# Moving score products and guard rows to other steps of a pipelined transformer block

## What was changed

The lists that place the uses are rewritten. Among the hidden tiles the second, third and further early groups come one place earlier: tile 0 now has S uses 0 and 1, tile 1 has 2 and 3, tile 2 has 4 and 5, tile 3 has 6 alone; from tile 4 on nothing moves. Among the attention steps, steps 1 and 2 have two S uses each in place of one, step 10 has one in place of two, and the last S use comes in step 18 in place of 19. The guard of query tile 2 moves from step 7 to step 5 and that of query tile 3 from step 21 to step 20. POOL's split of the maxima now stands one step ahead of the guard: step 4 in place of 5, and step 19 in place of 20. The number of instructions and what they compute stay as they were.

```diff
-FEED_AT = {0: S(0), 1: S(1, 2), 2: S(3, 4), 3: S(5, 6), 4: [("G", 0)] + S(7), 5: S(8, 9), 6: S(10), 7: S(11, 12), 8: S(13),
+FEED_AT = {0: S(0, 1), 1: S(2, 3), 2: S(4, 5), 3: S(6), 4: [("G", 0)] + S(7), 5: S(8, 9), 6: S(10), 7: S(11, 12), 8: S(13),
            9: S(14), 10: [("G", 1)] + S(15), 11: S(16), 12: S(17, 18), 13: S(19), 14: S(20, 21), 15: S(22, 23)}
 FEED_USES = [u for j in sorted(FEED_AT) for u in FEED_AT[j]]
-STEP_USES = {s: S(23 + s) for s in range(1, 10)}
-STEP_USES.update({s: S(24 + s) for s in range(11, 20)})
-STEP_USES.update({10: S(33, 34), 21: [("G", 3)]})
-STEP_USES[7].append(("G", 2))
+STEP_USES = {s: S(25 + s) for s in range(3, 19)}
+STEP_USES.update({1: S(24, 25), 2: S(26, 27), 20: [("G", 3)]})
+STEP_USES[5].append(("G", 2))
...
 GUARD_AT = {s: u[1] for s, us in STEP_USES.items() for u in us if u[0] == "G"}
-GUARD_SPLIT = {5: 2, 20: 3}
...
                 for s in range(STEPS):
-                    if s in GUARD_SPLIT:
-                        split_max(i, GUARD_SPLIT[s])
+                    if s + 1 in GUARD_AT:
+                        split_max(i, GUARD_AT[s + 1])
```

## What the kernel has to compute

```python
h = layernorm(x, gamma1, beta1)
Q, K, V = h @ Wq + bq, h @ Wk + bk, h @ Wv + bv      # 16 heads of 32
scores = jnp.where(causal, Q @ K^T / sqrt(32), -inf)
x1 = x + (softmax(scores) @ V) @ Wo + bo
h2 = layernorm(x1, gamma2, beta2)
x2 = x1 + gelu(h2 @ W1 + b1) @ W2 + b2
return x + gate * (x2 - x)
```

## Baseline

| | |
|---|---|
| median of 3 runs | 2751.83 us (2749.0 to 2752.1) |
| profiled execution | 2751.83 us, span 2750.1 us |
| mean granted TensorE clock | 0.974 |
| PE busy | 2637.8 us (96%) |
| DVE busy | 1933.0 us (70%) |
| ACT busy | 1405.5 us (51%) |
| POOL busy | 655.0 us (24%) |
| chain that ended last, by engine | PE 85%, DVE 8%, issue 2%, ACT 2% |

### Profiler output for the unedited kernel

One profiled execution on the slowest core, in us unless ns is written; L12 is line 12 of the kernel. 1 busy time (PEld: TensorE's weight loads), 2 busy tenths in 40 slices (PEclk: granted clock), 3 DMA queues, 4 the chain that ended last, 5 costly groups with the idle time before them and its releaser, 6 DMA issues.

```text
span 2750.1 us, 50562 instructions
## 1 busy us (share of the span) xinstructions
PE 2637.8 (96%) x19262; PEld 1430.4 (52%) x19262; DVE 1933.0 (70%) x4272; ACT 1405.5 (51%) x2339; POOL 655.0 (24%) x1310
## 2 busy tenths in 40 slices
PE   7858999999999999999999999999999999999989
PEld 5534554555555455555545555554555555455544
DVE  3575877768687776868777686877768687776852
ACT  3374462735546273554627355462735546273641
POOL 1232131322213132221313222131322213132220
PEclk9658999999999999999999999999999999999999
DMA  4412113031211203121130312113031211303000
GB/s 130 101 62 47 37 35 70 17 78 32 62 37 34 70 17 78 32 62 39 33 70 17 78 32 62 39 30 73 17 78 32 62 38 33 71 17 77 25 16 16
DMA packets 209537, 134.38 MB, mean 49 GB/s; under 512 B 86928, under 2 KB 179088, under 8 KB 208784
## 3 DMA queue, kind: packets, MB, share of 16 engines
q1 hardware_dynamic: 203616, 129.56, 18.9%
q10 hardware_dynamic: 5680, 1.60, 0.3%
HBM read 46.69 MB, written 16.78 MB: 23 GB/s over the span
## 4 chain that ended last, share of the span: by engine, by line
PE 85%; DVE 8%; issue 2%; ACT 2%; ACTq 1%; POOL 1%; SPq 0%; DMA 0%; POOLq 0%; DVEq 0%
PE dense L841 23%; PE dense L855 19%; PE score L806 17%; PE dense L868 5%; PE trans L756 4%; DVE score L1179 3%; PE value L928 3%; PE score L900 3%; DVE pt_lo L1059 2%; PE dense L737 2%; PE score L906 2%; PE trans L841 2%; PE trans L868 2%; PE value L930 1%; PE score L911 1%
## 5 line engine op out<-in xcount | busy, mean ns | idle before, releaser
L622 ACT ACTIVATE probs<-trans,small 128x512 f32<-128x512 f32 (+1 forms) x704 | 518.9, 739 | 364.7 <-PE trans L756 310.5
L1059 DVE TENSOR_TENSOR pt_lo<-probs,pt_hi 128x512 f16<-128x512 f32 (+1 forms) x704 | 490.0, 698 | 243.8 <-PE value L930 191.4
L855 PE MATMUL dense<-w_hi,g_all 128*128 128x512 f16 x2048 | 648.8, 379 | 2.5 <-DVE out_sb L1211 2.5
L499 POOL TENSOR_SCALAR_AFFINE_SELECT probs<-probs 128x128 f32<-128x128 f32 (+2 forms) x704 | 302.5, 430 | 1043.4 <-ACT probs L622 1041.1
L612 ACT ACTIVATE probs<-dense,b,small 128x512 f32<-128x512 f32 x240 | 186.7, 778 | 471.4 <-PE dense L841 471.2
L575 ACT ACTIVATE pt_hi<-probs 128x512 f16<-128x512 f32 (+1 forms) x704 | 409.7, 582 | 18.3 <-POOL probs L499 11.3
L855 PE MATMUL dense<-w_lo,g_all 128*128 128x512 f16 x1024 | 387.8, 379 | 0.0
L841 PE MATMUL dense<-h_hi,w_hi 128*128 128x512 f16 x960 | 364.6, 380 | 1.4 <-DVE h_lo L1046 1.4
L841 PE MATMUL dense<-h_lo,w_hi 128*128 128x512 f16 x960 | 364.4, 380 | 0.0
L841 PE MATMUL dense<-h_hi,w_lo 128*128 128x512 f16 x960 | 364.3, 380 | 0.0
L1179 DVE CUSTOM_DVE_ANT_0 score<-score,mask_wide 128x512 f32<-128x512 f32 (+1 forms) x512 | 318.1, 632 | 42.0 <-PE score L900 39.9
(11 more groups left out here) (188 smaller groups left out, 3956.8 us busy)
## 6 DMA issues: line engine op xcount, KB each, us to landing
stacks<-g_all SPq DMA_DIRECT2D x384, 128.0 KB, 2.4
xn<-in_x SPq DMA_DIRECT2D x64, 256.0 KB, 2.9
out<-out_sb SPq DMA_DIRECT2D x64, 256.0 KB, 2.0
base<-in_x SPq DMA_DIRECT2D x60, 256.0 KB, 2.9
g_all<-in_L_cond_W SPq DMA_DIRECT2D x4, 2048.0 KB, 8.9
stacks<-max_rows SPq DMA_DIRECT2D x128, 4.0 KB, 1.8
base<-in_x ACTq DMA_DIRECT2D x2, 512.0 KB, 5.2
stacks<-in_L_cond_Wq SPq DMA_DIRECT2D x1, 1024.0 KB, 8.2
```

The source lines that it names most:

```text
L499: pool.affine_select(out=own, in_=own, compare_op=ALU.is_ge, fill=0.0, base=0, pattern=[[0, heads], [1, P]], channel_multiplier=-1).then_i ...
L622: act.activation(probs[:, g % 3, 0:width], trans_ps[g % 2][:, 0:width], ACT.Exp, bias=log_p, scale=exp_scale).then_inc(exp_done, 1)
L855: mm = pe.matmul(ff_ps[:], gsrc[:, j, t * P:(t + 1) * P], wsrc[:, j], start=(n == 0), stop=(n == F_MMS - 1))
L1059: dve.tensor_tensor(pt_lo[:, g % 2, 0:width], probs[:, g % 3, 0:width], pt_hi[:, g % 3, 0:width], ALU.subtract).then_inc(p_low, 1)
```

## On the chip

New time over old: 1.0054, so slower.

| | before | after |
|---|---|---|
| median | 2751.8 us (2749.0 to 2752.1, 5 runs) | 2765.69 us (2762.67 to 2769.52, 5 runs) |
| ratio, 95% interval | | 1.0054 (1.004 to 1.0069) |
| profiled execution, span | 2751.83, 2750.1 us | 2762.72, 2761.0 us |
| PE busy | 2637.8 us (96%) | 2631.6 us (95%) |
| DVE busy | 1933.0 us (70%) | 1928.6 us (70%) |

The kernel became 13.9 us slower, 0.5%; by the interval of the ratio that is 11 to 19 us. Every engine has as many instructions as before (50562 in all), and PE was busy for 6.2 us less. What grew is time in which PE stands still: 2761.0 - 2631.6 = 129.4 us, against 2750.1 - 2637.8 = 112.3 us before.

A forecast was written before the change was run, and what follows sets the result against it. PE, busy 96% of the span, was taken as the bound, so only gaps in its stream count. +16 us at round starts and -3 us in attention steps gave +13 us, 2765 us, range 2756 to 2774.

The forecast's parts named there:

- the wait for a PSUM bank at the start of each round: Start of each round: second score use waits until DVE has read the last value projection; 1.1 us, 15 times, +16 us.
- smaller term, for the attention steps: Attention steps: waits removed and new gaps net an estimated -0.2 us an item, -3 us in all.
- No slack gives the gap back: Start of each round: no slack behind the 1.1 us gap makes up for it, so all 15 count.
- new gaps in steps 2 and 3: Attention steps: doubled uses leave a new gap of about 1.1 us in step 3 and some 0.3 in step 2.
- The wait of the guard of query tile 2: Attention steps: PE's wait for DVE before this guard, moved two steps ahead, shrinks by about 0.5 us an item.
- that for the low half of the context: Attention steps: PE's wait for the transposed context's low half shrinks 0.3 us an item, step 10 having one maximum less.
- DVE's earlier read: Attention steps: one read more in DVE's idle 1.80 us shortens its later queue and gives some 0.8 us back.
- The strongest way to the other side: Steps 3 to 8 absorb doubled uses, waits of about 1.3 us an item vanish, new gap covered: about 2749 us.

## Looking back

### Why the prediction was right

The forecast was 2765 us, slower by 13 us; 2765.69 us was measured, slower by 13.9 us. The main cause is the one that it named, the wait for a PSUM bank at the start of each round. Its smaller term, for the attention steps, had the right sign but was too large.

**The second score use meets a bank that is still full.** This is the main cause. The change puts the second score use (one group's score products) directly behind the first, and its PSUM bank holds the last value projection until DVE has read it. In the trace before, PE went on to its dense matmuls at 1555.70 us while that read ended at 1556.75; I took 1.1 us a round, 16 us in all (15 x 1.1 is 16.5). In the trace after, PE's stream slips by 1.11 us there, and with the uses moved among the hidden tiles alone a round grew by 1.12 us (15 rounds: 16.8 us) and the kernel took 2767.89 us, against 2749.5 us for the kernel before beside it. When the last projection was written to another bank, with every use left in its new place, the gap closed and the kernel took 2746.31 us. So it is the hand-over of the bank that costs, and neither the place of the use nor the work in its neighbourhood. The Trainium skill, "PSUM — Partial Sum Buffer", section "PSUM bank collisions raise a hardware error", wants PSUM guarded by bank and partition quadrant, not by address, so the use could not have gone ahead on a part of the bank that had been read already; no run here tried that.

**No slack gives the gap back.** PE is busy 96% of the span before. With the uses moved among the hidden tiles alone, a round grew by 1.12 us on average, the full slip of 1.11 us. With the whole change it grew by 1.04 us, 14.5 us over 14 rounds, since the attention steps gave 0.09 us back.

**The attention steps balance out.** I expected about 1.4 us of new gaps in steps 2 and 3, paid back by waits that go away later, -0.2 us a round in sum. The new gaps there are 0.20 + 0.18 + 1.09 = 1.47 us. The wait of the guard of query tile 2 (0.58 us) and that for the low half of the context (0.31 us) went, as forecast. With this half of the change alone a round took 160.34 us in place of 160.43, -0.09 us, or -1.3 us for 15 rounds where I had -3. I also had DVE's earlier read give 0.8 us back by shortening its later queue. That size came out, but in part by luck: only the delays of about 0.19 and 0.24 us in steps 4 and 8 were waits for DVE's maxima, and the larger part was a wait of 0.45 us for the first exponential in step 2, which went because PE now waits earlier in that step for the maxima. The sum had nothing for a new wait of 0.22 us for POOL ahead of the guard of query tile 3, whose split now stands only one step ahead. The kernel with this half alone took 2747.19 us, ratio 0.9994 (0.9985 to 1.0003), so that this half changes the time at all is not shown.

**The strongest way to the other side failed on one assumption.** It had all waits of about 1.3 us an item in the attention steps vanish and the new gap there covered, for about 2749 us in all. Waits of that size did vanish, but new ones came in their place: the gap of 1.09 us in step 3 is there, because DVE works through its list in order and the wanted maximum stands behind the first low probabilities, which wait for ACT. The Trainium skill, "PSUM — Partial Sum Buffer", section "Engine vs sequencer instructions", calls the queue of VectorE strictly first in, first out; the trace agrees, as DVE stood idle for 1.29 us while the score product in question already lay in its bank.

**The sum hid two small misses.** The wait for the bank was put at +16 us and came to 16.8 (1.12 us in each of 15 rounds), the attention steps were put at -3 us and came to -1.3. Together that is 15.5 us by the length of the rounds, 2.5 more than the forecast of 13. The medians differ by 13.9 us, and by 16.2 against the 23 runs of the kernel before, so that 13 and 13.9 lie so near is in part luck. The single profiled executions differ by only 10.9 us; of the missing part 3.9 us lie in item 0, ahead of all rounds, where the granted clock differed (below).

### What to carry to other kernels

When two users share PSUM banks in turn, look at what the bank held before the first of them: moving a use ahead of a stretch of dense matmuls can expose the eviction of a quite different stage, here 1.1 us in each of 15 rounds. The size of an entry in the list of waits says little alone: 26.4 us of waits for the maxima stood in a kernel that was no slower, because they replaced others, while 14.5 us of waits in a stretch that had next to none before were the loss. With two banks, avoid three uses in a row; the third waited for DVE here, 0.48 us each time.

### What the runs showed of the hardware that I had not expected

In item 0, which has no dense filling, PE's granted clock goes up and down: from 107.3 to 179.3 us of the kernel before it was between 0.50 and 0.74 in stretches of 12 us. From DVE's last read of item 0's value projection to its first of item 1 it took 169.3 us before (95.3 to 264.6), 169.0 with the uses moved among the hidden tiles alone and 169.2 with only the second score use put back behind hidden tile 0. But it took 166.4 us with the attention steps changed alone, 165.4 after and 165.3 with the last projection in another bank. The difference begins at the same stage in each, 48 to 60 us behind the first of these two reads. Columns: the stretch and its length, busy time (count) of PE, PE loads, DVE, ACT, POOL, then granted clock, DMA share and GB/s; first the kernel before:

```profile
143.30:155.30 12.00, 12.00 (x80) 8.18 (x79) 6.59 (x21) 6.37 (x10) 1.12 (x3) 0.54 0.01 2
```

With the second score use put back, and after:

```profile
139.30:151.30 12.00, 12.00 (x63) 8.48 (x64) 6.22 (x18) 6.66 (x11) 1.26 (x4) 0.50 0.01 2
```

```profile
142.10:154.10 12.00, 11.54 (x99) 8.11 (x99) 7.17 (x23) 8.10 (x14) 2.17 (x6) 0.74 0.01 2
```

In all three PE was busy without a break, as the profile counts it, in the 12 us ahead of this stretch, at a granted clock of 0.50, the lower level of 1.2 GHz. In the kernel after the clock rises to the upper level, 2.4 GHz, within this stretch; in that with the second score use put back it has not risen by its end. The same stretch had 0.56 with the hidden tiles alone changed, 0.69 with the attention steps alone and 0.74 with the last projection in another bank, so the kernels with the higher clock there are those with the shorter item 0. Two kernels with the same attention steps (with the second score use put back, and after) thus differ by 3.8 us in item 0. With one profile of each it stays open whether the changed lists have a part in when the clock rises; of the 13.9 us nothing is put down to it.
